# A small vision transformer: three query and key blocks of 128, fronts two images ahead, maxima's transfers issued by ScalarE

**Trace summary.** How to read it: one execution, slowest core, us unless ns; L and a number is a source line. 1 busy time by engine, 2 the same in 40 slices (tenths; PEclk the granted TensorE clock), 3 DMA queues, 4 the chain that set the end, 5 groups by cost and what they waited for, 6 DMA issues and landing times.

```text
span 409.3 us, 8691 instructions
## 1 busy us (share of the span) xinstructions
PE 355.9 (87%) x3096; PEld 265.8 (65%) x3096; DVE 290.7 (71%) x750; ACT 221.8 (54%) x440; POOL 156.7 (38%) x325
## 2 busy tenths in 40 slices
PE   2998979669899999999999999999999998878644
PEld 2988558446567676677667767666776766557533
DVE  2222353984758878878878788887888878686686
ACT  1533334455465566656566565656646565574753
POOL 4777501032443434334443542444344243353110
PEclk9999999999999999999999999999999999989867
DMA  7512302520412223031221313123031312000008
GB/s 207 161 24 48 59 0 59 83 83 12 118 36 84 60 60 107 21 110 50 69 79 42 107 32 99 54 66 92 28 114 30 95 50 68 2 2 2 0 16 293
DMA packets 33737, 27.83 MB, mean 68 GB/s; under 512 B 7198, under 2 KB 33244, under 8 KB 33696
## 3 DMA queue, kind: packets, MB, share of 16 engines
q1 hardware_dynamic: 30240, 24.70, 21.0%
q0 software_dynamic: 1184, 1.58, 1.7%
q10 hardware_dynamic: 2272, 1.01, 1.3%
HBM read 4.85 MB, written 3.15 MB: 20 GB/s over the span
## 4 chain that ended last, share of the span: by engine, by line
PE 58%; DVE 13%; SPq 9%; DMA 8%; ACT 7%; issue 4%; POOL 0%; DVEq 0%; ACTq 0%
SPq L264 9%; PE bank L1086 7%; DMA QS<-MT 7%; PE bank L955 6%; PE bank L1097 5%; PE bank L1175 4%; PE bank L1118 4%; PE bank L1156 3%; PE bank L1160 3%; PE bank L1207 2%; PE bank L1070 2%; PE bank L1191 2%; DVE MX L697 2%; PE bank L1139 2%; PE bank L1113 2%
## 5 line engine op out<-in xcount | busy, mean ns | idle before, releaser
L475 ACT ACTIVATE PT<-bank 128x512 f32<-128x512 f32 x144 | 82.2, 594 | 17.1 <-PE bank L1156 14.0
L697 DVE TENSOR_REDUCE MX<-bank 128x2 f32<-128x512 f32 x96 | 64.4, 684 | 8.9 <-PE bank L1119 6.9
L330 POOL TENSOR_TENSOR CARRY<-CARRY 1x1 f32<-1x1 f32 x96 | 17.7, 185 | 128.0 <-ACT PT L475 127.9
L334 POOL TENSOR_SCALAR_AFFINE_SELECT PT<-PT 128x256 f32<-128x256 f32 x144 | 66.3, 473 | 0.0
L319 POOL TENSOR_TENSOR PART<-RES,PART 96x512 bf16<-96x512 f32 x31 | 35.7, 1151 | 75.6 <-ACT PART L455 73.7
L1086 PE MATMUL bank<-XNT,WA 96*96 96x256 f32 x256 | 61.4, 383 | 1.0 <-issue 0.6
L695 DVE TENSOR_REDUCE MX<-bank 128x4 f32<-128x512 f32 x48 | 33.0, 687 | 27.8 <-PE bank L1114 27.8
L1086 PEld LDWEIGHTS bank<-XNT,WA 96*96 96x96 f32 x256 | 39.4, 163 | 11.6 <-issue 1.5
L1118 PE MATMUL bank<-KS,QS 96*128 96x256 bf16 x192 | 37.4, 276 | 2.5 <-DVE MX L695 2.5
L448 ACT ACTIVATE PART<-bank,BQK 96x256 bf16<-96x256 f32 x64 | 26.3, 459 | 20.8 <-PE bank L1086 20.8
L1156 PE MATMUL bank<-QS,KS 98*128 98x256 bf16 x192 | 28.8, 272 | 7.7 <-DMA QS<-MT 7.1
(11 more groups left out here) (138 smaller groups left out, 670.3 us busy)
## 6 DMA issues: line engine op xcount, KB each, us to landing
QS<-PART SPq DMA_DIRECT2D x96, 96.0 KB, 2.9
KS<-PART SPq DMA_DIRECT2D x93, 96.0 KB, 3.0
out<-HT SPq DMA_DIRECT2D x8, 384.0 KB, 2.7
X<-x SPq DMA_DIRECT2D x8, 96.0 KB, 5.5
QS<-MT SPq DMA_DIRECT2D x48, 4.0 KB
G<-x,I POOLq DMA_INDIRECT x34, 2.4
IR<-ix1r SPq DMA_DIRECT2D x1, 512.0 KB, 4.1
WA<-wa SPq DMA_DIRECT2D x1, 432.0 KB
```

The lines of the kernel that those rows point to most:

```text
L334: pool.affine_select(out=e, in_=e, compare_op=ALU.is_ge, fill=0.0, base=0, pattern=[[0, n], [1, P]], channel_multiplier=-1).then_inc(cut_o ...
L475: nc.scalar.activation(PT[:, v, :], BANK[T_BANK[(SU * par + v) % 2]][:, :], ACT.Exp, scale=SCALE).then_inc(exp_ok, 1)
L697: nc.vector.reduce_max(MX[:, 1, HG * g + 2 * r - 2:HG * g + 2 * r], bank[:, :].rearrange("p (h k) -> p h k", h=2), AX.X).then_inc(max_ok, 1)
```

**Starting point.**

| what | value |
|---|---|
| time, median of 3 runs | 414.67 us (414.36 to 415.77) |
| the profiled execution | 411.41 us, its span 409.3 us |
| busy share of the span | TensorE 87%, VectorE 71%, ScalarE 54%, GpSimd 38% |
| busy of 20 us, from 240 to 260 us | TensorE 19.35, VectorE 16.98, ScalarE 12.36, GpSimd 7.64 |
| granted TensorE clock, 240 to 260 us | 1.00 |

**Task.**

```python
h = tokens(x)                                   # (16, 256, 192)
qkv = (layernorm(h) @ W_attn + b_attn).reshape(b, s, 3, 12, 16)
scores = einsum('bqhd,bkhd->bhqk', q, k) / 4    # causal: -inf above the diagonal
out = einsum('bhqk,bkhd->bqhd', softmax(scores), v).reshape(b, s, 192)
h = h + out @ W_proj + b_proj
h = h + fff(layernorm(h), weights_in, weights_out)
```

**Change tried.** Queries and keys become three blocks of 128 rows, each with both: 0 to 63 are queries, rows 64 to 127 keys. A contraction over 192 is cut into a wide part of 128 rows and a rest of 64 rows. The rests of the queries' first two blocks (rows 64 to 127 of the array) are issued in turn with those of the values (rows 0 to 63), and the third block's with those of the projection. The front is that of image b+2: QS and KS have three buffers, VA four, PART two sets. ScalarE normalises the tokens (VectorE did), copies the values (VectorE added a bias there), and issues the three small transfers of the maxima after its copies; SyncE issues the other stacks alone. The values' bias goes through the projection once, as a constant row BPV, and GpSimd adds it to the residual. The bank of the maxima's transposes, and the order of work in a step, change on all engines; the tokens of the last images are built during the first step.

```diff
-                    for k in range(2):
-                        ins = nc.tensor.matmul(bank[0:HALF, m * S:(m + 1) * S], WA[:, k, (2 * w + m) * HALF:(2 * w + m + 1) * HALF],
-                                               XNT[:, k, :], start=k == 0, stop=k == 1)
+            def qk_wide(b, w):
+                bank = keys_bank(b) if w else BANK[MB]
+                for m in range(2 - w):
+                    nc.tensor.matmul(bank[:, m * S:(m + 1) * S], WQ[:, 0, (2 * w + m) * P:(2 * w + m + 1) * P],
+                                     XNT[:, 0, :], start=m == 0, stop=False, skip_group_check=True)
+            def qk_narrow(b, w, m):
+                return nc.tensor.matmul(bank[:, m * S:(m + 1) * S], WQ[REST:P, 1, (2 * w + m) * P:(2 * w + m + 1) * P],
+                                        XNT[REST:P, 1, :], start=False, stop=True, skip_group_check=True)
+            def values_narrow(b, t):
+                return nc.tensor.matmul(BANK[MA][:, t * D:(t + 1) * D], XNT[0:REST, 0, t * P:(t + 1) * P], WV[0:REST, 1, :],
+                                        start=False, stop=True, skip_group_check=True)
+            def queries_and_values_narrow(b):
+                for x in range(2):
+                    q = qk_narrow(b, 0, x)
+                    v = values_narrow(b, x)
...
+            def keys_and_project_narrow(b, old):
+                for x in range(2):
+                    if b is not None and x == 0:
+                        q = qk_narrow(b, 1, x)
+                    if old is not None:
+                        p = project_narrow(old, x)
...
             def maxima(b, g):
                 act.wait_ge(mt_ps, b.count(G, g + 1))
-                bank = MA if g == 0 else MB
-                nc.scalar.copy(MT[:, g, :], BANK[bank][0:2 * HG, 0:S // 2].bitcast(bf16)).then_inc(mt_ok, 1)
+                nc.scalar.copy(MT[:, g, :], BANK[O_BANK[1]][0:2 * HG, 0:S // 2].bitcast(bf16)).then_inc(mt_ok, 1)
+                act.wait_ge(mt_ok, b.count(G, g + 1))
+                act.dma_start(QS[b.off % RING][KQ:KM, HG * g:HG * (g + 1), :], MT[:, g, :]).then_inc(m_in[g], 16)
...
+            # ScalarE, in place of VectorE
+            def norm(b):
+                for t in range(TT):
+                    ins = nc.scalar.activation(XN[:, t, :], HT[:, k, :], ACT.Identity, bias=NMR[:, k:k + 1], scale=RSTD[:, k:k + 1])
+            def values(b):
+                nc.scalar.copy(VA[b.off % VRING][:, :, :, 0:HS], BANK[MA][:, 0:2 * D].rearrange("p (t h d) -> p t h d", t=TT, h=H))
...
-                        sp.wait_ge(mt_ok, b.count(G, g + 1))
-                        sp.dma_start(QS[par][KQ:KM, HG * g:HG * (g + 1), :],
-                                     MT[:, g, :]).then_inc(m_in, 16)
...
+                for k in TERMS[w][n]:
+                    sp.dma_start(dst[HS * k:HS * (k + 1), :, :].rearrange("r h s -> r (h s)"),
+                                 parts(f)[n][EMB * w:EMB * (w + 1), :, :].rearrange("p m s -> p (m s)"))
...
             # VectorE, end of a step
-                nc.vector.tensor_tensor(H2[:, :, :], H2[:, :, :], BP[:, :].rearrange("p (a d) -> p a d", a=1).broadcast_to([P, 2, D]), ALU.add)
-                nc.vector.tensor_scalar(hv, H2[:, :, :], 1.0, None, ALU.mult)
-                nc.vector.tensor_scalar(MV[:, bass.ds(b.count(TT), TT), :], MV2[:, :, :], 1.0, None, ALU.mult)
```

More of the change, by code:

```diff
@@ L19 @@
 QD = 4
+BLOCKS = 2 * D // P
+CHUNKS = (IMG // 2) ** 2 // P
+OHRING = 3
 NQ = NT // QD
@@ L113, in vit_tower_kernel @@
         XN = sb("XN", [P, TT, D])
[L114 to L119, removed]
+        XNT = sb("XNT", [P, 2, S])
+        PART = [sb(f"PART{i}", [P, BLOCKS, S], bf16) for i in range(2 * PARTS)]
+        RES = sb("RES", [P, BLOCKS, S])
+        QS = [sb(f"QS{i}", [KM, H, S], bf16) for i in range(RING)]
+        KS = [sb(f"KS{i}", [KM, H, S], bf16) for i in range(RING)]
+        VA = [sb(f"VA{i}", [P, TT, H, 32]) for i in range(VRING)]
         MX = sb("MX", [P, TT, H])
@@ L190, in vit_tower_kernel @@
             sem(n) for n in ("xn_ok", "xt_ps", "xnt_ok", "qk_ps", "p0_ok", "r_ok", "p1_ok", "p2_ok")]
-        stacked = [sem(f"stacked_{w}") for w in "qk"]
+        stacked = [[sem(f"stacked_{w}{i}") for i in range(2)] for w in "qk"]
         v_ps, v_ok = sem("v_ps"), sem("v_ok")
@@ L194, in vit_tower_kernel @@
             sem(n) for n in ("s_ps", "max_ok", "mh_ok", "mp_ok", "mt_ps", "mt_ok")]
-        st_ps, exp_ok, av_ps, ot_ok, m_in, cut_ok, carried = [sem(n) for n in ("st_ps", "exp_ok", "av_ps", "ot_ok", "m_in", "cut_ok", "carried")]
+        st_ps, exp_ok, av_ps, ot_ok, cut_ok, carried = [sem(n) for n in ("st_ps", "exp_ok", "av_ps", "ot_ok", "cut_ok", "carried")]
+        m_in = [sem(f"m_in{g}") for g in range(G)]
         t1_ps, rc_ok, on_ok, t2_ps, ont_ok, pj_ps, h2_ok = [
@@ L287, in _ @@
[L287 to L293, removed]
+            sp.dma_start(BVC[:, :], bvc).then_inc(ld_late, 16)
+            sp.dma_start(BP[:, :], bp.rearrange("(a n) -> a n", a=1).broadcast_to([P, D])).then_inc(ld_late, 16)
+            sp.dma_start(WP[:, 0, :], wp[REST:D, :]).then_inc(ld_late, 16)
@@ new lines, in _ @@
+            sp.dma_start(WP[0:REST, 1, :], wp[0:REST, :]).then_inc(ld_late, 16)
+            sp.dma_start(IDB[:, :], identb).then_inc(ld_late, 16)
+            sp.dma_start(MASKQ[:, :, :], maskq.rearrange("q (a k) -> q a k", a=1).broadcast_to([P, 4, P])).then_inc(ld_late, 16)
+            sp.dma_start(WIN[:, :, :], wint.rearrange("(k p) n -> p k n", k=2)).then_inc(ld_late, 16)
+            for i in range(RING):
+                sp.dma_start(KS[i][KQ:KM, :, :].rearrange("r h s -> r (h s)"), onesk).then_inc(ld_ones, 16)
@@ new lines, in stack @@
+            def stack(f, w, n):
+                sp.wait_ge((p0_ok, p1_ok, p2_ok)[n], f.count(2, 2))
+                dst = (QS, KS)[w][f.off % RING]
+                for k in TERMS[w][n]:
+                    sp.dma_start(dst[HS * k:HS * (k + 1), :, :].rearrange("r h s -> r (h s)"),
+                                 parts(f)[n][EMB * w:EMB * (w + 1), :, :].rearrange("p m s -> p (m s)")).then_inc(stacked[w][f.off % 2], 16)
+            first = Image(0, 0)
+            stack(first, 0, 0)
+            for part in range(1, PARTS):
+                for w in range(2):
+                    stack(first, w, part)
@@ L295, in _ @@
+            for n in range(1, B):
+                f = Image(0, n)
+                if n > 2:
+                    sp.wait_ge(st_ps, SU * (n - 2))
+                for part in range(PARTS):
+                    for w in range(2):
+                        stack(f, w, part)
             for k in range(NQ):
@@ L316, in low, with biased @@
                 pool.wait_ge(p1_ok, b.count(2, w + 1))
[L317 to L320, removed]
+                if b.first:
+                    pool.wait_ge(p2_ok, 1)
+                pool.tensor_tensor(parts(b)[2][:, ROUNDS[w], :], RES[:, ROUNDS[w], :], parts(b)[1][:, ROUNDS[w], :], ALU.subtract).then_inc(p2_ok, 1)
+            def biased(b):
+                pool.wait_ge(xn_ok, b.count(1, 1))
+                if b.first:
+                    pool.wait_ge(bpv_ok, 1)
+                hv = HT[:, TT * b.off:TT * (b.off + 1), :]
+                pool.tensor_tensor(hv, hv, BPV[:, :].rearrange("p (a d) -> p a d", a=1).broadcast_to([P, TT, D]), ALU.add).then_inc(hb_ok, 1)
             def causal(b, g, own):
@@ L348, in step @@
                     causal(b, g, 1)
[L350 to L356, removed]
+                if f.off < B:
+                    low(f, 0)
+                    low(f, 1)
+            low(Image(0, 0), 1)
+            low(Image(0, 1), 0)
+            low(Image(0, 1), 1)
+            for n in range(B):
+                step(Image(0, n))
             causal(Image(0, B - 1), 2, 0)
@@ new lines, in maxima, with step @@
+                act.wait_ge(mt_ok, b.count(G, g + 1))
+                act.dma_start(QS[b.off % RING][KQ:KM, HG * g:HG * (g + 1), :], MT[:, g, :]).then_inc(m_in[g], 16)
+            def step(b, par):
+                f = b + 2
+                has_front, has_ahead = f.off < B, f.off + 1 < B
+                if has_ahead:
+                    norm(f + 1)
+                if has_front:
+                    values(f)
+                    first_part(f, 0)
+                maxima(b, 0)
+                exp(b - 1, 1 - par, 6)
+                exp(b - 1, 1 - par, 7)
+                exp(b - 1, 1 - par, 8)
+                out_group(b - 1, False)
+                if has_front:
+                    middle(f, 0)
+                maxima(b, 1)
+                if has_front:
+                    first_part(f, 1)
@@ L503, in step @@
                 exp(b, par, 0)
                 exp(b, par, 1)
-                maxima(b, 1)
+                out_group(b - 1, True)
                 exp(b, par, 2)
-                if has_back:
-                    outputs_t(b - 1)
+                if has_front:
+                    middle(f, 1)
+                exp(b, par, 3)
                 if has_ahead:
```

(258 more changed lines are left out.)

447 lines of the change are left out of this document (202 added, 245 removed).

**Estimate beforehand.** TensorE was taken to bound the kernel. Products and overlap save 1.9 us a step, plus 0.2 us fewer waits, less 0.4 us new ones: 1.7 us over 14 steps, 24 us, giving 391 us, range 381 to 403.

**Effect.** The kernel now needs 5.7% less time.

The changed kernel takes 391.0 us (median of 10 runs, 388.08 to 392.63) against 414.52 us (10 runs) before: a ratio of 0.943, with a 95% interval of 0.939 to 0.947, or 23.5 us less.

A forecast was written before the change was run, and what follows sets the result against it.

The forecast's parts named there:

- Three blocks for four: TensorE's queries and keys: six products of 256 columns in place of eight, saving 0.88 us a step.
- Rests side by side: TensorE's narrow parts on different row halves overlap, hiding three times 0.33 us, 1.0 us a step; chance three in four.
- the forecast without overlap: TensorE's narrow parts do not run side by side: the saving is 0.8 to 1.1 us a step, 11 to 15 us.
- VectorE gives up work: VectorE drops normalisation (2 x 654 ns), values (2 x 353 ns) and bias addition (551 ns), staying below the shorter step.
- 0.2 us less in waits for the maxima: Waits for the maxima in each step shrink by some 0.2 us, added to the saving.
- 0.4 us of new waits: New waits in each step cost about 0.4 us, taken off the saving.
- ScalarE's order may cost part of the gain: ScalarE takes on two of VectorE's tasks and three transfer issues, about 1 us net; its order may cost some gain.
- 1.7 us over 14 steps: The net saving of each image step, 1.7 us, counted over 14 steps: 24 us.
- the start and the end cancelling: The start gains nothing because a second front moves there, and the last steps give that back; no separate size.

**Why the total came out as forecast, and where the steps behind it failed.**

**The main cause.** TensorE has fewer products to do, and some of them run side by side. Its products of queries, keys, values and projection take 4.66 us of a step after the change and 6.43 before, and a step went from 17.72 to 15.96 us; all else in it, waits included, stayed at 11.3 us. That the products carry about half of the gain was shown by putting them back: with the rests (the parts of 64 rows) run over all rows, none beside another, the kernel took 394.9 us, with two more products besides 402.7, against 391.0 changed and 414.5 before. This accounts for 11.7 of the 23.5 us. The other 11.8 us were not tied by a run to one part of the change. In the run with the products put back the rest of a step is 0.48 us shorter than before (10.81 against 11.29 us), over twelve steps about 6 us. Two waits in TensorE's list before, 0.23 us a step for the transfers of the maxima and 0.25 us for ScalarE's copy of the transposed tokens, do not stand in the list of that run (it has 0.28 us for ScalarE's exponentials instead, behind a product whose records are partly missing); which edit removed them was not tried. The changed kernel loses the same 0.5 us again, of which its longer waits for the maxima and their transfers show 0.27. The fronts two ahead and GpSimd's bias addition were not undone alone.

**Three blocks for four: 0.88 us a step forecast.** It held. Two products put back lengthened the step by 0.87 us.

**Rests side by side: 1.0 us a step forecast, with three chances in four that they overlap.** They do overlap, and TensorE saves 0.78 us of product time a step. The failed step is that this would shorten the step by as much: without the overlap it was 0.28 us longer, and the kernel 3.9 us slower. TensorE was not without gaps: over ten steps it waited 3.6 us for the first maxima and 2.0 us for their transfers, and without the overlap 2.9 us for the first maxima and none for the transfers. So the forecast without overlap failed too, 0.8 to 1.1 us a step and 11 to 15 us in all: that kernel gained 1.48 us a step and about 19.6 us. (By the prediction's own terms, less 0.4 and plus 0.2 us of waits, its step would have gained 0.7 us.)

**VectorE gives up work, "which keeps it below the shorter step".** The direction was right, the reason failed. The prediction read the normalisation's mean of 654 ns as work; the same operation took as little as 366 ns in the kernel before, and 361 ns on average when the changed kernel gave it back to VectorE, so a good part of it was waiting. And it counted busy shares, by which VectorE had room. With normalisation and values given back to VectorE, 1.42 us of work a step, the kernel took 412.5 us and the gain was gone. With two waits added on GpSimd, which only keep its long operations off the maxima, the same kernel took 384.3 us. So the relief mattered by keeping VectorE's small operations on the maxima out of GpSimd's stretches, not by its microseconds.

**0.2 us less in waits for the maxima, 0.4 us of new waits.** Neither size came out. TensorE's listed waits for the maxima and their transfers went from 4.8 to 5.6 us over ten steps, so they grew by about 0.1 us a step, while the 0.25 us for the copy of the transposed tokens ended. Behind the wait for the maxima stands a collision that the kernel before already had: of VectorE's two small operations on the first maxima one takes up to 1.8 us instead of 0.17 while GpSimd computes differences. It costs VectorE 1.9 us a step now and 1.1 before. Two waits on GpSimd removed it and brought 391.0 down to 383.4 us; the kernel before was not run with such waits.

**ScalarE's order may cost part of the gain.** ScalarE's exponentials do wait behind its copies of the maxima, 0.7 us a step. With the maxima's transfers issued by SyncE this wait was gone, the transposed scores waited 5.9 us over ten steps for the transfers in place of 2.0, and the kernel took 389.9 us, within the spread of the changed one. A loss in time is not shown.

**1.7 us over 14 steps, the start and the end cancelling.** The step gained 1.76 us, close to the forecast, but twelve full steps gained 21.3 us, a thirteenth without a front 1.4 us, the start nothing, and the end lost 3.2 us, partly at half the clock after TensorE had idled. That 391 us is so close is partly luck: an overlap counted too high stood beside gains that the sum did not have.

**What to carry to other kernels.**

Look at the duration of the smallest operation on the chain, not only at its line's mean: an operation of eight elements that takes ten times its median is waiting, and the record of the engine that ends at the same moment names the cause. Work saved on the busiest engine need not shorten the step while that engine still waits in it: 0.78 us saved were worth 0.28 us here, and 0.40 us once the largest wait was gone. And when an operation is moved between engines, ask which long operations its neighbours will now meet, since 1.4 us of work cost 1.5 us a step here and almost nothing (0.03 us) once the collision was gone.

**What the hardware showed that was not expected.**

VectorE's small operation on SBUF data was held for as long as GpSimd ran, over two GpSimd operations in a row: 1.81 us against 0.17, ending within 0.02 us of GpSimd's end. With GpSimd's operations placed after it, it took 0.17 us. VectorE's maxima, read from PSUM banks, kept their 0.67 to 0.69 us throughout. The Trainium skill, "SBUF — State Buffer", section "SBUF: two separate sides", says that VectorE, in a mode that uses two ports or with two inputs in SBUF, and GpSimd share a pair of ports under an exclusive lock, and that the later one blocks for the whole of the other's instruction. The traces agree, and here the block lasted over two instructions.

Float32 products on different halves of the array's rows ran beside each other: four records of 256 columns with four of 192 took 1.06 us, where over all rows, one after another, they took 1.52. The Trainium skill, "TensorEngine Tiling (Array Packing)", section "Tiling Modes", says that different tiles can load weights and multiply in parallel, which agrees with the 0.46 us saved.
